# Row-maximum pieces in single PSUM banks, one lifted key chunk, and a new place for the side work of the last chunk

**Profile.** How to read it: one execution, slowest core, us unless ns; L and a number is a source line. 1 busy time by engine, 2 the same in 40 slices (tenths; PEclk the granted TensorE clock), 3 DMA queues, 4 the chain that set the end, 5 groups by cost and what they waited for, 6 DMA issues and landing times. The chain is left out here.

```text
span 338.7 us, 5697 instructions; the slowest of 8 cores (333.3 to 338.7 us)
## 1 busy us (share of the span) xinstructions
PE 319.1 (94%) x2002; PEld 189.7 (56%) x2002; DVE 251.6 (74%) x517; ACT 188.1 (56%) x386; POOL 94.4 (28%) x126
## 2 busy tenths in 40 slices
PE   6799999999999999999999999999999878999784
PEld 2238676656665454666564456576645544665552
DVE  6536387978989889889697976757777389756764
ACT  1333423454754766557486776776767546657313
POOL 9803113325241000243310024330003413313432
PEclk9899999999999999999999999999999999999899
DMA  5942232782961000055376000000000000000001
GB/s 103 241 167 100 105 108 79 122 152 42 109 96 48 3 3 0 2 80 62 51 94 188 0 2 0 5 0 2 0 2 0 5 0 1 2 33 31 3 0 62
DMA packets 12556, 17.80 MB, mean 53 GB/s; under 512 B 1840, under 2 KB 6448, under 8 KB 12528
## 3 DMA queue, kind: packets, MB, share of 16 engines
q1 hardware_dynamic: 12528, 17.44, 24.7%
HBM read 8.65 MB, written 3.15 MB: 35 GB/s over the span
## 5 line engine op out<-in xcount | busy, mean ns | idle before, releaser
L1132 ACT ACTIVATE probs<-psum 128x512 f32<-128x512 f32 (+4 forms) x302 | 149.8, 560 | 74.6 <-PE psum L954 72.2
L1267 DVE TENSOR_REDUCE tops<-psum 128x2 f32<-128x1024 f32 x96 | 114.2, 1222 | 28.2 <-PE psum L922 27.0
L954 PE MATMUL psum<-q_st,k_st 128*128 128x512 f32 (+7 forms) x432 | 106.7, 342 | 0.2 <-DMA q_st<-shift_rows 0.2
L922 PE MATMUL psum<-k_st,q_st 126*128 126x512 f32 (+1 forms) x320 | 102.6, 409 | 1.2 <-DMA k_st<-parts_k 0.6
L954 PEld LDWEIGHTS psum<-q_st,k_st 128*128 128x128 f32 x432 | 69.9, 189 | 36.8 <-ACT probs L1132 18.9
L1262 DVE CUSTOM_DVE_ANT_0 psum<-psum,edge 128x512 f32<-128x512 f32 (+1 forms) x128 | 68.4, 585 | 16.8 <-PE psum L922 16.2
L1405 POOL TENSOR_TENSOR probs<-probs,cut 128x256 uint32<-128x256 uint32 x64 | 47.7, 752 | 117.0 <-ACT probs L1132 115.2
L975 PE MATMUL psum<-probs,v_st 128*17 128x512 f32 (+7 forms) x864 | 75.5, 439 | 2.2 <-POOL probs L1405 1.7
L922 PEld LDWEIGHTS psum<-k_st,q_st 126*128 126x128 f32 x320 | 53.7, 189 | 38.7 <-issue 16.7
L975 PEld LDWEIGHTS psum<-probs,v_st 128*17 128x17 f32 x864 | 16.6, 95 | 25.1 <-issue 9.5
L1262 DVE DVE_READ_ACCUMULATOR2_ANT tops<- 128x1 f32 x128 | 18.1, 142 | 0.0
(11 more groups left out here) (84 smaller groups left out, 216.0 us busy)
## 6 DMA issues: line engine op xcount, KB each, us to landing
k_st<-parts_k SPq DMA_DIRECT2D x18, 256.0 KB, 5.8
q_st<-q_parts SPq DMA_DIRECT2D x42, 64.0 KB, 2.7
xT<-in_x_t SPq DMA_DIRECT2D x4, 512.0 KB, 11.3
q_parts<-parts_q SPq DMA_DIRECT2D x4, 512.0 KB, 2.7
xqT<-in_xq_t SPq DMA_DIRECT2D x2, 512.0 KB, 8.9
x_res<-in_x_own SPq DMA_DIRECT2D x1, 1024.0 KB, 5.9
k_st<-parts_k SPq DMA_DIRECT2D x12, 64.0 KB, 2.2
out<-x_res SPq DMA_DIRECT2D x3, 256.0 KB, 2.2
```

The costliest lines, as they stand in the source:

```text
L922: last = nc.tensor.matmul(slot(item)[:, half, :keys], q_st[:TOP_ROW, n % QBUFS, p, half, at:at + P], k[:TOP_ROW, pair, kc * CH:kc * CH + k ...
L954: last = nc.tensor.matmul(slot(use)[:, 0, at * cols:(at + 1) * cols], k[:, pair, kb * P:(kb + 1) * P], q_st[:, n % QBUFS, p, half, columns ...
L1132: nc.scalar.activation(probs[:, s % PROBS, h + 1 - n:h + 1, columns(s)], slot(use)[:, 0, :n * cols].rearrange("p (h q) -> p h q", h=n), AC ...
L1267: last = nc.vector.tensor_reduce(top, slot(item)[:, :, :keys], AX_X, ALU.max)
```

**Timings so far.**

| what | before |
|---|---|
| median of three runs | 337.42 us |
| the profiled execution's own time | 340.44 us |
| its span on the slowest core | 338.7 us |
| spans of the eight cores | 333.3 to 338.7 us |
| TensorE busy | 319.1 us (94%) |
| VectorE busy | 251.6 us (74%) |
| ScalarE busy | 188.1 us (56%) |
| GpSimd busy | 94.4 us (28%) |
| wake matmuls of 128 columns between 50 and 63 us | 28, 3.9 us |
| VectorE's maskings of diagonal pieces (L1262) | 128, 68.4 us, and 18.1 us to read the accumulators |
| VectorE's reductions of the other pieces (L1267) | 96, 114.2 us |
| TensorE busy from 264 to 290 us | 21.71 us of 26 |

**Task.**

```python
Q, K, V = (split_heads(x @ w, 16) for w in (qw, kw, vw))        # x: 4 x 2048 x 256, head size 16
score = einsum('bhqd,bhkd->bhqk', Q, K) / sqrt(256)
score = score - 1e10 * (1.0 - causal)
attn = einsum('bhqk,bhkd->bhqd', softmax(score), V)
x = layernorm(x + merge_heads(attn) @ ow)
xq, xs = mx_quantize(x)              # blocks of 32, nearest value of an fp6 e2m3 grid
wq, ws = mx_quantize(weight)
x = layernorm(x + (xq * xs) @ (wq * ws).T + bias)
```

**Patch.** The four PSUM banks of the pieces were a ring of two pairs. Now they are given out one by one, the one used longest ago first: a wide diagonal piece takes two banks, which need not be neighbours; a wide full piece takes two neighbours; a piece of at most 256 keys takes one bank for both halves. Each half of a diagonal piece has its own signal and release. Only the first key chunk is lifted (`LIFTED = 1`); the second comes from the copied stack. The diagonal of chunk 0's pieces is masked by a TensorE matmul that adds the edge, and VectorE reduces both halves at once (`MASKED = (0,)`). The side items of the last chunk are listed one by one with the step that each follows, and the scheduler's constants are other numbers.

```diff
+LIFTED = 1
-SLOTS = 2
-PE_COLUMN, PAIR_OF_PASSES, PV_COLUMN, PV_FIXED, SWITCH = 0.4515, 858, 1.67, 20, 95
+PE_COLUMN, LOAD_WEIGHTS, PAIR_OF_PASSES, PV_COLUMN, PV_FIXED, SWITCH = 0.4555, 108, 858, 1.67, 20, 110
-LIFT_LEAD, K_LEAD, Q_LEAD = 15000, 30795, 21554
+LIFT_LEAD, K_LEAD, Q_LEAD = 11289, 23774, 30458
-LAST_STAGES = {
-    0: [("turn_heads", 0), ("quantise",)], 1: [("attn_x", 0)], 2: [("attn_out", 0), ("turn_heads", 1), ("attn_x", 1)],
-    3: [("norm1", 0), ("attn_out", 1), ("grid", (0,)), ("norm1", 1)], 4: [("linear_x", 0)], 6: [("weights",)], 8: [("grid", (1,))],
-    10: [("turn_deq", 0), ("linear_x", 1)], 12: [("moments", 0)], 14: [("linear", 0)],
-    16: [("norm2", 0), ("turn_deq", 1)], 18: [("linear", 1), ("moments", 1), ("attn_x", 2), ("turn_heads", 2)],
-    20: [("norm2", 1), ("attn_out", 2), ("norm1", 2)], 22: [("grid", (2,))]}
+LAST_ITEMS = [
+    ('turn_heads', 0), ('quantise',), ('attn_x', 0), ('attn_out', 0), ('turn_heads', 1), ('attn_x', 1),
+    ('norm1', 0), ('attn_out', 1), ('grid', (0,)), ('norm1', 1), ('linear_x', 0), ('weights',), ('grid', (1,)),
+    ('turn_deq', 0), ('linear_x', 1), ('moments', 0), ('linear', 0), ('norm2', 0), ('turn_deq', 1), ('linear', 1),
+    ('moments', 1), ('attn_x', 2), ('turn_heads', 2), ('norm2', 1), ('attn_out', 2), ('norm1', 2), ('grid', (2,))]
+LAST_AT = (0, -1, 0, 1, 1, 1, 2, 3, 3, 3, 4, 6, 8, 10, 11, 12, 15, 16, 14, 19, 19, 19, 19, 20, 21, 21, 22)
-EARLIER, LATER = {"waiting": 378, "urgent": 853, "piece": 166, "score": 61, "pv": -27}, 759
-WAKE_TIME, WAKE_MARGIN, LATER_FRONT, SPACING = 215, 100, -74, 0
-MASKED = ()
-BEHIND, LEAD = 2424, 1474
+EARLIER, LATER = {"waiting": 414, "urgent": 304, "piece": 166, "score": 18, "pv": 25}, 87
+WAKE_TIME, WAKE_MARGIN, LATER_FRONT, SPACING = 215, 100, -114, 5345
+MASKED = (0,)
+BEHIND, LEAD = 3929, 1474
+PIECE_BANKS = (4, 5, 6, 7)
...
+def choose(item, turn):
+    single = sorted(PIECE_BANKS, key=turn)
+    if banks_of(item) == 1:
+        return single[:1]
+    if by_half(item):
+        return sorted(single[:2])
+    return list(min(zip(PIECE_BANKS, PIECE_BANKS[1:]), key=lambda banks: max(map(turn, banks))))
+
+def banks_of(item):
+    return 2 if item[0] == "piece" and 2 * item[-1] > CH else 1
+
+def by_half(item):
+    return item[0] == "piece" and item[4] == item[3] // 2 and item[1] not in MASKED
...
-    jobs = [*lift("k", 0, 1), *lift("k", 1, 0, 1), *asked(0, 0), *keys(0, 0), *v(0), *v(1), *keys(0, 1), *asked(0, 1), *v(2), *v(3),
+    jobs = [*lift("k", 0, 1), *keys(0, 0)[1:], *asked(0, 0), *keys(0, 0)[:1], *v(0), *v(1), *keys(0, 1), *asked(0, 1), *v(2), *v(3),
...
@@ def copies(oc, kc):
-            return TERMS * (PAIRS if (oc, kc // 2) == (0, 0) else 1)
+            return TERMS * (PAIRS if oc == 0 and kc < LIFTED else 1)
@@ def keys_ready(g, p, kc):
-            return lifted("k", kc, d) if g == 0 and kc < 2 else (stacked[oc][kc], copies(oc, kc) * LANDED)
+            return lifted("k", kc, d) if g == 0 and kc < LIFTED else (stacked[oc][kc], copies(oc, kc) * LANDED)
...
@@ TensorE, def piece(n, p, j, kc, keys):
-                pe.wait_ge(*free_for(item))
                 masks = kc == j // 2 and n in MASKED
-                for half in range(2):
-                    last = nc.tensor.matmul(slot(item)[:, half, :keys],
-                                            q_st[:TOP_ROW, n % QBUFS, p, half, at:at + P],
-                                            k[:TOP_ROW, pair, kc * CH:kc * CH + keys], start=True, stop=not masks)
                 if masks:
                     once(edge_ready, 1)
-                    for half in range(2):
-                        last = nc.tensor.matmul(slot(item)[:, half, keys - 2 * P:keys], ident_r[:],
+                for half in range(2):
+                    if AFTER[item][half:half + 1] and AFTER[item][half]:
+                        pe.wait_ge(*read_by(AFTER[item][half]))
+                    last = nc.tensor.matmul(part_of(item, half, keys), q_st[:TOP_ROW, n % QBUFS, p, half, at:at + P],
+                                            k[:TOP_ROW, pair, kc * CH:kc * CH + keys], start=True, stop=not masks)
+                    if masks:
+                        last = nc.tensor.matmul(part_of(item, half, keys)[:, keys - 2 * P:], ident_r[:],
                                                 edge_r[:, CH - 2 * P:], start=False, stop=True)
-                last.then_inc(made(item)[0], 1)
+                    if half or by_half(item) and len(HOME[item]) > 1:
+                        last.then_inc(made(item)[0], 1)
@@ VectorE, def piece(n, p, j, kc, keys):
-                if kc == j // 2 and n not in MASKED:
-                    dve.wait_ge(*made(item))
+                if by_half(item):
                     for half in range(2):
-                        src = slot(item)[:, half, :keys]
-                        last = nc.vector.tensor_tensor_reduce(out=src, in0=src, in1=edge[:, CH - keys:], scale=1.0,
-                                                              scalar=LOWEST, op0=ALU.add, op1=ALU.max,
-                                                              accum_out=top[:, half:half + 1])
+                        dve.wait_ge(made(item)[0], made(item)[1] - (len(HOME[item]) > half + 1))
+                        src = part_of(item, half, keys)
+                        nc.vector.tensor_tensor_reduce(out=src, in0=src, in1=edge[:, CH - keys:], scale=1.0,
+                                                       scalar=LOWEST, op0=ALU.add, op1=ALU.max,
+                                                       accum_out=top[:, half:half + 1]).then_inc(freed(item)[0], 1)
                 else:
                     dve.wait_ge(*made(item))
-                    last = nc.vector.tensor_reduce(top, slot(item)[:, :, :keys], AX_X, ALU.max)
-                last.then_inc(freed(item)[0], 1)
+                    nc.vector.tensor_reduce(top, both_of(item, keys), AX_X, ALU.max).then_inc(freed(item)[0], 1)
```

More of the change, by code:

```diff
@@ L173, in rest @@
     at = CHUNK_FIRST[-1]
-    for k, items in LAST_STAGES.items():
-        beside[at + k] += items
+    turn = {item: (LAST_AT[k], k) for k, item in enumerate(LAST_ITEMS)}
+    chain = [("quantise",), ("weights",), ("linear", 0)]
+    follows = list(zip(chain, chain[1:]))
+    for u in range(EARLY):
+        own = [(name, u) for name in ("turn_heads", "attn_out", "norm1")] + [("grid", (u,))]
+        own += [(name, u) for name in ("turn_deq", "linear", "norm2")]
+        follows += list(zip(own, own[1:]))
+        follows += [(("attn_x", u), ("attn_out", u)), (("norm1", u), ("linear_x", u)), (("linear_x", u), ("linear", u)),
+                    (("moments", u), ("norm2", u)), (("norm2", u - PAIR), ("attn_x", u))]
+    assert all(turn[a] < turn[b] for a, b in follows if a in turn and b in turn)
+    for k, item in zip(LAST_AT, LAST_ITEMS):
+        beside[at + k].append(item)
     late = range(EARLY, NU)
@@ L202, in plan @@
     banks = {b: [0.0, b] for b in range(BANKS)}
-    slots = [0.0] * SLOTS
+    piece_banks = {b: [0.0, b] for b in PIECE_BANKS}
     turns = itertools.count(BANKS + 1)
@@ L245, in needs, with oldest, take_piece_bank @@
         first = ("lift", "q", 0, d) if n == 0 else ("queries", n)
-        return first, ("lift", "k", kc, d) if g == 0 and kc < 2 else ("stack", oc, kc)
+        return first, ("lift", "k", kc, d) if g == 0 and kc < LIFTED else ("stack", oc, kc)
+    def oldest(item):
+        return choose(item, lambda b: piece_banks[b][1])
+    def take_piece_bank(b, free):
+        piece_banks[b] = [free, next(turns)]
     def piece_cost(item):
-        diagonal = item[4] == item[3] // 2 and item[1] not in MASKED
-        return 2 * (DVE_COLUMN * item[-1] + DIAGONAL_FIXED) if diagonal else DVE_COLUMN * 2 * item[-1] + DVE_FIXED
+        return 2 * (DVE_COLUMN * item[-1] + DIAGONAL_FIXED) if by_half(item) else DVE_COLUMN * 2 * item[-1] + DVE_FIXED
     def gives(item):
@@ L356, in piece_ready @@
             return None
-        return max([done[a] for a in asks] + [slots[0]])
+        return max([done[a] for a in asks] + [piece_banks[oldest(queue[p_next][1])[0]][0]])
     def do_piece():
@@ L364, in do_piece @@
         masks = item[4] == item[3] // 2 and n in MASKED
-        at = pe(ready, 2 * PE_COLUMN * (item[-1] + 2 * P * masks))
-        slots[:] = slots[1:] + [on("dve", at, piece_cost(item))]
+        own = oldest(item)
+        half = PE_COLUMN * (item[-1] + 2 * P * masks)
+        at = [pe(ready, half), pe(piece_banks[own[-1]][0], half)]
+        if by_half(item):
+            free = [on("dve", t if len(own) > 1 else at[1], piece_cost(item) / 2) for t in at]
+        else:
+            free = [on("dve", at[1], piece_cost(item))]
+        for k, b in enumerate(own):
+            take_piece_bank(b, free[min(k, len(free) - 1)] if len(own) > 1 else free[-1])
         flat.append(item)
@@ L385, in do_score @@
         credit += rate() * weight[s] * count / HG
-        at = act_on(pe(score_ready(), max(PE_COLUMN * cols, 60 * count)), cols)
```

(82 more changed lines are left out.)

41 lines of the change are left out of this document (19 added, 22 removed).

**Effect.** New time over old: 0.9834, so faster.

| | before | after |
|---|---|---|
| median of four runs | 337.47 us | 332.2 us (331.57 to 332.72) |
| ratio to before | | 0.9834, 95% interval 0.9805 to 0.9864 |
| span on the slowest core, profiled execution | 338.7 us | 330.9 us |
| spans of the eight cores | 333.3 to 338.7 us | 326.2 to 330.9 us |
| VectorE's masked halves | 128, 68.4 us | 112, 59.2 us |

The change made the kernel 1.7% faster, 5.3 us by the medians. L955 of after is the projection of keys and queries, L981 the lift, L941 the wakes, L1016 a piece, L1019 its masking matmul, L1046 a score and L1067 the product with the values.

What follows compares the result with a forecast made beforehand. The prediction took TensorE's queue to bound the kernel, with the opening also held by order, landings and VectorE. It summed 2 + 1.5 + 0.5 = 4 us, from 337.4 to 333.4 us, range 329.5 to 338.0 us.

Steps and rivals of the forecast that it cites:

- The opening: Before the first score at 62.63 us: lifts removed, masking matmuls added, held by order, landings and VectorE; 2 us net gain expected.
- two lifts fewer: Before the first score: two key lifts and their VectorE subtractions removed, about 4.4 us of TensorE.
- 16 masking matmuls more: Chunk 0's diagonal pieces: some 3.4 us added at 0.2 us each, much of it where fillers stood.
- The shift rows: Before the first score: turned by 52.2 us, they leave only at 60.16 us, their transfer standing behind query work.
- The banks: In the stream: weight loads wait 16.3 us on VectorE's releases of bank pairs; much overlaps running matmuls, so 1.5 us gained.
- The early release: In the stream: single release frees the first half of a diagonal piece 0.87 us sooner.
- The last chunk: In the last chunk: TensorE's share falls to seven and eight tenths, 4.3 us idle; new places return about 0.5 us.
- The way to the other side: In the opening: chunk 0's wide pieces wait for the copied chunk's 5.8 us landing, first shift slips 3 us; 339.5 us; slower 0.15.

**Why the prediction was right, and where its terms missed.**

The measured gain of 5.3 us, from 337.5 to 332.2 us, lies near the 4 us that were forecast, and the direction was right. Its parts were sized differently, the banks were priced from a row that did not move, and that errors of both signs nearly cancelled is in part luck.

**The main cause.** The largest part of the gain, 4.3 us, lies between the first score and the end of the seventh of eight chunks, and it comes from a pair of things that do nothing alone: the pieces' PSUM banks given out and freed singly, and the program order that other scheduler constants make for them. All of the change but the banks, with pairs freed together as before, took 344.26 us, 1.97% over the kernel before. The single banks with the order of before, its two lifts and its masks took as long as before, ratio 0.9995 (0.9956 to 1.0033). The whole change under the old constants gave 0.9988, the new constants alone 1.0115. All together give 0.9834. A model that adds the effects of parts cannot get this.

**The opening, forecast as 2 us.** The steps were: two lifts fewer, 4.4 us; 16 masking matmuls more, 3.4 us, partly over fillers; net 2 us. The 4.4 us is half of the 8.79 us that 48 key lifts took on core 5, whose granted clock was 0.50 from 14.6 to 18.0 us, within them. On cores 2, 3, 4 and 7 of the same execution they took 7.04 to 7.15 us. The 24 key lifts that stay took 3.6 us in the trace after. A masking matmul took 0.12 us, so the sixteen took 1.9 us, not 3.4 us. The term failed in another way too: the median core's first score moved by only 0.2 us, from 58.7 to 58.5 us. The time saved was spent at once. The program now does eight of twelve projections before the first score, not seven, and 26 pieces, not 24. A projection and four piece matmuls of 512 columns take 2.65 us, from 54.43 to 57.08 us after. So some 2.6 us of TensorE work left the later chunks. That is an estimate; no run moved this work alone. Twelve filler matmuls fewer give back some 1.2 us, as six take 0.6 us. These terms add up to 0.3 us won, and 0.2 us was measured. Counted with the work drawn forward, the opening gave some 2.8 us.

With the new constants alone in the old kernel the first score came 3.4 us later. In the changed kernel, putting the second lifted chunk back moved it 7.4 us later and put the kernel at 1.0048 of before. Putting the masks back on VectorE moved it 2.6 us later in one execution, and left the later chunks at 201.0 us. So the copied chunk and, less surely, the masks pay for the work drawn forward.

**The shift rows.** The prediction blamed the late transfer of the shift rows, the negated row maxima, for part of the opening: it left at 60.16 us, behind query work. It now leaves at 47.69 us on the same core, 12.5 us earlier, and the score follows only 2.9 us earlier there, because other matmuls stand before it. An early operand is worth what the program order lets be done with it.

**The banks, forecast as 1.5 us of the 16.3 us that weight loads waited.** The mechanisms were named right, a half freed earlier and narrow pieces in half the space. The early release was given as 0.87 us, which adds two durations that overlap: the two reads of a piece of 512 columns start 0.65 us apart (101.12 and 101.76 us on core 5 before). Under the new order these mechanisms are worth several times the forecast. Narrow pieces laid over two banks again cost 2.9% of the time, about 10 us, and halves signalled and freed together cost 1.0%, 3.4 us. Fixed pairs freed together cost 3.6%, about 12 us, 10.1 us of it between the first score and the end of the seventh chunk. Against the kernel before, whose order was fitted to pairs, that stretch fell by 4.3 us, from 205.2 to 200.9 us. Of this, 2.6 us is the estimate for work drawn forward. The other 1.7 us is near the 1.5 us forecast, but it is only what that subtraction leaves, and where it came from stays open.

It does not show in the row that the forecast was sized from: weight loads waited 16.3 us on VectorE before and 16.5 us after. It does not show in the time that TensorE had no matmul in flight while it waited for these reads either: 0.5 us before and 1.0 us after. Between kernels of the new order that second row does follow the loss: 8.3 us with pairs, 7.1 us with narrow pieces over two banks, 2.8 us with joint halves and 1.0 us after. So the runs show the single banks sparing the new order some 10 us of stalls that the old order did not have.

The Trainium skill, "Perfetto Trace Analysis", section "Identifying the Most-Contended Engine", says that matmul busy time is not a good measure of how near TensorE is to its limit. The traces agree: from the first score to the end of the seventh chunk TensorE is busy for 203.2 of 205.2 us on core 3 before and 199.0 of 200.8 us on core 1 after, 99% in both, and still the stretch shrank by 4.4 us between them. The page "PSUM — Partial Sum Buffer" of the Trainium skill, section "Summary: rules for kernel authors", wants a read of PSUM beside a running matmul to be in another bank, or at least another quadrant. The changed kernel keeps to another bank: a narrow piece with both halves in one bank has one signal and one release, and only pieces over two banks are read while the other half may still be written. No run here broke this rule.

**The last chunk, forecast as 0.5 us.** It shrank from 50.6 to 49.0 us by the medians. On cores whose granted clock stayed at 1.00 through it, it shrank from 50.1 us to 47.8 to 48.0 us. With the side items alone put back in their old places such cores took 50.1 to 50.3 us, and the kernel was 1.1 us slower by the ratios, though those intervals overlap. So the new places are worth 2.2 us of this chunk at a full clock, half of the 4.3 us that TensorE stood idle there, and the term was too small. Why 0.5 us of the 4.3 was taken, the prediction does not say.

**A term that was not in the sum.** What follows the last chunk has the same program in both kernels, yet the cores' own remainders have a median of 20.9 us, not 20.1. They go with the clock. Cores whose granted clock stayed at 1.00 there took 19.0 us after (cores 4 and 6) and 19.0 to 19.6 us before (0, 1 and 6). The others had a stretch at 0.50 and took 20.4 to 21.5 us after (six cores) and 20.1 to 20.5 us before (five cores). The change does not bring a lower clock by the runs: the mean granted clock over whole executions is 0.992 for both kernels, over 32 records of a core after and 152 before.

**The way to the other side, 339.5 us.** It had chunk 0's wide pieces wait for the copied chunk, and the first shift slip by 3 us. The chunk's transfers took 5.8 us to land as feared, but value projections stood in the program meanwhile: TensorE ran 32 value matmuls (7.07 us) from 19.84 us until the first piece at 26.56 us, and no wait of a piece on a stack transfer shows on any core. The first shift was turned at 45.45 us on core 5, not at 50.78.

**What to carry to other kernels.**

Where buffers and program order are both fixed ahead, a change of the buffers alone can measure as zero, and the order alone as a loss (here 2%); try them together, and take one out of the joined version to learn its worth. Put small tiles into small buffers: with four banks, packing two halves of a narrow piece into one bank was worth about three times the early release of a half. Between versions of one program order, size a buffer wait by the time in which TensorE has no matmul in flight, not by the idle time of its weight loads. Read the marks of a stage on all cores, and the granted clock beside every duration that becomes a price.

**What the runs showed of the hardware.**

The same program on eight cores reaches the first score within 0.03 us on six of them (58.46 to 58.49 us after), although their first lifts started between 6.62 and 7.76 us, and on the two others, whose lifts started at 8.96 and 9.28 us, 0.9 and 1.3 us later. First lifts that start a little late are absorbed by the opening. A later start is not made up in the seven chunks: those two cores took 200.8 and 201.0 us for them, as the others did.

The granted clock of TensorE had two levels: 1.00, which is 2.4 GHz, and 0.50, which is 1.2 GHz. On core 0 after it was 0.50 from 260.4 to 263.8 us, 1.00 from 264 to 308 us and about 0.5 again from 308.2 to 311.6 us; it stayed at 1.00 on cores 4 and 6 of the same execution, until 326 us. Before the first fall TensorE had been busy for 99% of some 200 us. The stretch at 0.50 within the last chunk cost some 1.3 us there: 49.1 to 49.2 us on five cores against 47.8 to 48.0 us on three. A like stretch in the key lifts of core 5 before cost some 1.7 us: 8.79 us against 7.04 to 7.15 us.
